# Biases of the recurrence and router: into the PSUM banks by ScalarE instead of TensorE, from step 25 on

## The chip, the core and the metric

The program runs on one core of one Trainium2 chip. The metric is the device time of one execution in microseconds. The kernel before took 238.72 us (median of 3 runs, 238.48 to 239.91).

## The reference

The inputs are x (128 sequences of 64 steps, 256 features), an initial state `cond_1024` (128x256), the weights of a recurrent layer, of a router over 8 experts, and of the 8 experts (256x256 each).

```
xW = x @ Wx + b                              # for every step
h(t+1) = tanh(h(t) @ Wh + xW(t))             # 64 steps, h(0) = cond_1024
logits = hs @ router_w.T + router_b          # 8 per token
w = max(softmax(logits)); e = argmax(logits) # top-1 routing
out = x + w * (hs @ expert_w[e].T + expert_b[e])
```

## The kernel before, in words

128 sequences lie on the 128 partitions, so a step t of the recurrence handles 128 tokens. Its pre-activation is built in one of three PSUM banks, `acc[t % 3]`, 264 columns wide: 256 for the state and 8 for the router's logits of the token before. Every product in single precision is made from two halves (`_hi`, `_lo`), so a product of 256x256 takes six matmuls with 128 contraction rows each.

While the recurrence runs, finished tokens are sorted by expert: each is written to a row of `sorted_rows` in HBM (one indirect DMA on GpSimd for each step, `scatter_rows`, L393), and 128 sorted rows at a time are loaded back as a tile (`load_tile` on SyncE, L315), transposed, multiplied by their expert's matrix and written to the output (`scatter_result`, L403). There are 71 tiles in 9 rounds; a table made on VectorE tells for each round which rows and which matrix. Tile q is multiplied in step `STEP[q]` (lines 76 to 80): tiles 0 to 4 in steps 22 to 26, none in 27 and 28, and one in every step from 29 to 86. The recurrence ends with step 63.

Nothing is planned at run time: each engine has one list of instructions written out by these loops, and semaphores tie the lists together. The order on TensorE in a step t with a tile is (lines 875 to 911): `turn_h(t)`, two transposes of h after `tanh(t)`; `turn` of the coming tile; `project_end(t+2)`, three matmuls of x; `project_begin(t+3)`, the bias matmul and three matmuls of x; in some steps `table`; `recur_high(t+1)`, four matmuls that need `hh`; in the last step before a round `entries`, which loads the round's table into registers (L290); `recur_low(t+1)`, two matmuls that need `hl` and after which `tanh(t+1)` may start; `product`, the tile's seven matmuls; in every fourth step `rank`. In a step without a tile `project_begin(t+3)` stands behind `recur_low(t+1)`.

The bias matmul multiplies a matrix with two rows of ones, `two_ones`, by `b_parts`, in whose two rows the bias lies as a high and a low part. It is the first of its bank's group and starts it:

```
if t >= NA:
    pe.wait_ge(h_ready, t - NA + 1)
    if t > NA:
        pe.wait_ge(lg_ready, t - NA)
mm(a[:, 0:HW], two_ones[:, :], b_parts[:, :], start=True)
```

ScalarE's list in a step: `tanh(t)` (L450), `store_logits(t-1)` (L454), `h_high(t)` (two casts into `hh`, L459), `tile_high` (L489), every other step `x_high` (L443), and small pieces such as `exps`. In steps 3 to 17 it also makes `we_hi` of the experts' matrices (L465), which come by one load of 2 MB (L325). VectorE makes `hl` (L553), the tiles' results (L689), the choice of the expert and the tables.

Of the kernel before, what the change touches and what calls it, by code (L numbers as in the profile page):

```python
# [13 lines left out]
P = 128  # L14
T = 64
# [3 lines left out]
HW = D + E  # L19
# [56 lines left out]
STEP = []  # L76
# [3 lines left out]
TILE_AT = {s: q for q, s in enumerate(STEP)}  # L80
# [5 lines left out]
for _u in range(3, T // 2):  # L86
    X_HIGH[2 * _u - 5 if _u % 2 else 2 * _u - 6] = _u
    X_LOW[2 * _u - 4 if _u % 2 else 2 * _u - 5] = _u

RB = 14  # L90
RO = 8
RP = 3
XP = 3
NA = 3


def rnn_moe_kernel(nc, xT, x, cT, Wx, WhR, b2, weT, be, out):
    ctx = ExitStack()
    with ctx:
        def sb(name, shape, dt=F32):  # L100
            return ctx.enter_context(nc.sbuf_tensor(name, shape, dt))
# [4 lines left out]
        def sem(name):  # L106
            return ctx.enter_context(nc.semaphore(name))
# [8 lines left out]
        whr = sb("whr", [P, KC, HW])  # L116
        whr_hi = sb("whr_hi", [P, KC, HW], F32R)
        whr_lo = sb("whr_lo", [P, KC, HW], F32R)
        bias2 = sb("bias2", [2, HW])
        bias_hi = sb("bias_hi", [2, HW], F32R)  # L120
        b_parts = sb("b_parts", [P, HW], F32R)
        two_ones = sb("two_ones", [P, P], F32R)
# [61 lines left out]

        ring = sb("ring", [P, RB * RW])
        tile_in = [ring[:, i * RW:(i + 1) * RW] for i in range(RB)]
        we = ring[:, 0:KC * E * D].rearrange("p (k m) -> p k m", k=KC)
# [7 lines left out]
        acc = [ps(f"acc{i}", [P, 512]) for i in range(NA)]  # L195
# [30 lines left out]
        b_hi_ready = sem("b_hi_ready")  # L226
        b_lo_ready = sem("b_lo_ready")
        b_ready = sem("b_ready")
        we_hi_ready = sem("we_hi_ready")
        we_ready = sem("we_ready")  # L230
        be_hi_ready = sem("be_hi_ready")
# [7 lines left out]
        h_ready = sem("h_ready")  # L239
        lg_ready = sem("lg_ready")  # L240
# [17 lines left out]

        t_in = [sem(f"t_in{i}") for i in range(RB)]
        t_tr = sem("t_tr")  # L260
# [34 lines left out]
        def _(sp):  # L295
# [26 lines left out]
            load_rows(0)  # L322
            load_group(2)
            sp.dma_start(be2, be).then_inc(be_in, 16)
            sp.dma_start(we, weT.rearrange("p (k m) -> p k m", k=KC)).then_inc(we_in, 16)  # L325
            load_rows(1)
            load_rows(2)
# [93 lines left out]
        def _(act):  # L421
# [30 lines left out]
            def store_logits(t):  # L452
                act.wait_ge(pre_ready, t + 2)
                nc.scalar.copy(logit[:, t, :], acc[(t + 1) % NA][:, D:HW]).then_inc(lg_ready, 1)  # L454

            def h_high(t):
                for k in range(KC):
                    act.wait_ge(tr_ready, KC * t + k + 1)
                    nc.scalar.copy(hh[:, k, :], hTp[k][:, 0:P]).then_inc(hi_ready, 1)  # L459
# [33 lines left out]
            for t in range(LAST):  # L493
                if t < T:
                    tanh(t)
                if 1 <= t <= T:
                    store_logits(t - 1)
                if t < T:
                    h_high(t)
                q = TILE_AT.get(t + 1)  # L500
                if q is not None:
                    tile_high(q)
                if t in X_HIGH:
                    x_high(X_HIGH[t])
                if t - 1 in CHOOSE and t < T:
                    exps(CHOOSE[t - 1])
                if 3 <= t < 17 and t % 4 in (3, 0):
                    experts_high((t - 3 + 1) // 2 if t % 4 == 0 else (t - 3) // 2)
                if 2 <= t < 18 and t % 4 == 2:
                    bias_high((t - 2) // 4)  # L510
                if 4 <= t < 20 and t % 4 == 0:
                    bias_row((t - 4) // 4)
                if t == T:
                    exps(CHOOSE[T])
# [223 lines left out]
        def _(pe):  # L738
            def mm(out_, lhsT, rhs, start=False, stop=False):
                return nc.tensor.matmul(out_, lhsT, rhs, start=start, stop=stop, skip_group_check=True)  # L740

            def project_begin(t):
                a, u, cols = acc[t % NA], t // 2, slice(t % 2 * P, (t % 2 + 1) * P)
                if t >= NA:

                    pe.wait_ge(h_ready, t - NA + 1)
                    if t > NA:
                        pe.wait_ge(lg_ready, t - NA)
                mm(a[:, 0:HW], two_ones[:, :], b_parts[:, :], start=True)
                pe.wait_ge(xhi_ready, u)  # L750
                mm(a[:, 0:D], x_hi[u % XP][:, 0, cols], wx_hi[:, 0, :])
                mm(a[:, 0:D], x_hi[u % XP][:, 0, cols], wx_lo[:, 0, :])
                mm(a[:, 0:D], x_hi[u % XP][:, 1, cols], wx_hi[:, 1, :])
# [10 lines left out]
            def recur_high(t):  # L764

                n = slice(0, HW) if t < T else slice(D, HW)
                a = acc[t % NA][:, n]
                if t == T:
                    pe.wait_ge(lg_ready, T - NA)
                    mm(a, two_ones[:, :], b_parts[:, n], start=True)  # L770
                for k in range(KC):
                    pe.wait_ge(hi_ready, KC * (t - 1) + k + 1)
                    mm(a, hh[:, k, :], whr_hi[:, k, n])
                    mm(a, hh[:, k, :], whr_lo[:, k, n])
# [171 lines left out]
```

## Time and profile before

| What | Value |
|---|---|
| median of 3 runs | 238.72 us |
| profiled execution | 241.62 us, span of its trace 239.7 us |
| mean granted TensorE clock | 0.961 |
| TensorE matmul, busy | 215.5 us, 90% |
| VectorE, busy | 167.7 us, 70% |
| GpSimd, busy | 139.1 us, 58% |
| ScalarE, busy | 107.1 us, 45% |
| HBM traffic over the span | 282 GB/s |

A busy share is the time in which an engine had at least one instruction in work. Matmuls overlap one another, so the length of one is longer than its distance to the next. The chain of waits starts at the last instruction and goes back at each step to what released it. A timeline lists instructions with their start, their length and, in brackets, how long the engine was idle before and what ended it.

### The profile page before, as it was taken

How to read it: one execution, taken by the hardware profiler on the slowest of the kernel's cores; microseconds unless marked ns; L12 is line 12 of the kernel's file. 1: busy time of each engine (PE TensorE's matmuls, PEld its weight loads, DVE VectorE, ACT ScalarE, POOL GpSimd, SP SyncE). 2: the span in 40 equal slices, each digit the busy share in tenths (PEclk: the TensorE clock that was granted, in tenths of full speed). 3: DMA queues.
4: the chain of work that ended last, by engine and by line, in shares of the span. 5: the costliest groups of instructions: out<-in, count | busy, mean ns of one | idle time of the engine just before them, and what ended most of it. 6: DMA issues, size and time to landing. Idle time of an engine off the chain costs nothing.

```text
span 239.7 us, 5829 instructions
## 1 busy us (share of the span) xinstructions
PE 215.5 (90%) x1748; PEld 201.7 (84%) x1748; DVE 167.7 (70%) x721; ACT 107.1 (45%) x396; POOL 139.1 (58%) x168
## 2 busy tenths in 40 slices
PE   7899999999998999999999999999996989699700
PEld 3688889788998999999999999999986878599700
DVE  1557787885886688668867876788789876389700
ACT  2577778655544535353535463534351122133200
POOL 8000544615757375757675757575757777667750
PEclk9999999999999999999999999999997699799975
DMA  6999998869979988999899989648966469995210
GB/s 198 419 376 384 392 369 269 274 208 286 358 268 320 362 257 321 296 400 285 288 283 401 292 283 320 271 182 262 365 211 248 180 212 353 356 316 181 78 53 0
DMA packets 31669, 66.98 MB, mean 279 GB/s; under 512 B 4241, under 2 KB 13077, under 8 KB 31510
## 3 DMA queue, kind: packets, MB, share of 16 engines
q1 hardware_dynamic: 22692, 40.52, 52.4%
q0 software_dynamic: 8528, 25.70, 27.9%
q10 hardware_dynamic: 420, 0.40, 0.5%
q8 instruction: 15, 0.25, 0.4%
q14 instruction: 14, 0.11, 0.2%
HBM read 38.75 MB, written 28.77 MB: 282 GB/s over the span
## 4 chain that ended last, share of the span: by engine, by line
PE 72%; DMA 7%; POOL 6%; issue 5%; DVE 3%; SPq 2%; ACT 1%; ACTq 1%; DVEq 0%; POOLq 0%
PE acc L740 44%; PE py L740 14%; PE hTp L787 7%; PE tTp L827 4%; POOL out L403 4%; DMA ring<-sorted_rows 3%; POOL sorted_rows L393 3%; DMA bias<-b 2%; PE prk L740 2%; DMA sorted_rows<-rows,slot 1%; SPq L315 1%; DMA out<-tile_out,tile_id 1%; PE hTp L827 1%; DVE hl L553 1%; SPq L290 1%
## 5 line engine op out<-in xcount | busy, mean ns | idle before, releaser
L393 POOL DMA_INDIRECT sorted_rows<-rows,slot x64 | 63.3, 990 | 61.9 <-DVE slot L607 47.0
L403 POOL DMA_INDIRECT out<-tile_out,ring x55 | 54.5, 991 | 25.1 <-DVE tile_out L689 15.4
L450 ACT ACTIVATE rows<-acc 128x256 f32<-128x256 f32 x64 | 24.6, 384 | 48.0 <-PE acc L740 48.0
L553 DVE TENSOR_TENSOR hl<-hTp,hh 128x128 fp32r<-128x128 f32 x128 | 31.0, 284 | 16.8 <-ACT hh L459 16.2
L459 ACT CAST hh<-hTp 128x128 fp32r<-128x128 f32 x128 | 27.8, 269 | 31.4 <-PE hTp L787 31.4
L689 DVE SCALAR_TENSOR_TENSOR tile_out<-py,ring 128x256 f32<-128x256 f32 x52 | 25.1, 484 | 23.8 <-PE py L740 23.6
L740 PE MATMUL acc<-wx_lo,x_hi 128*128 128x256 f32 x124 | 40.0, 322 | 0.0
L740 PE MATMUL acc<-whr_hi,hh 128*128 128x264 f32 (+1 forms) x128 | 36.9, 308 | 0.0
L740 PE MATMUL acc<-whr_lo,hh 128*128 128x264 f32 (+1 forms) x128 | 33.9, 285 | 0.0
L740 PE MATMUL acc<-wx_hi,x_hi 128*128 128x256 f32 x124 | 31.9, 280 | 0.0
L740 PE MATMUL acc<-whr_hi,hl 128*128 128x264 f32 (+1 forms) x128 | 26.7, 290 | 2.0 <-issue 1.6
L740 PE MATMUL py<-we_hi,hs_hi 128*128 x104 | 27.9, 290 | 0.0
L740 PE MATMUL py<-we_lo,hs_hi 128*128 x104 | 27.7, 289 | 0.0
L740 PEld LDWEIGHTS acc<-whr_hi,hh 128*128 128x128 f32 x128 | 24.2, 189 | 2.4 <-ACT hh L459 0.3
L787 PE MATMUL hTp<-ident,rows 128*128 128x128 f32 x128 | 25.8, 284 | 0.1
L740 PE MATMUL acc<-wx_hi,x_lo 128*128 128x256 f32 x124 | 24.7, 281 | 0.0
L489 ACT CAST hs_hi<-tTp 128x256 fp32r<-128x256 f32 x52 | 19.8, 381 | 10.6 <-PE tTp L827 10.6
L740 PEld LDWEIGHTS acc<-whr_lo,hh 128*128 128x128 f32 x128 | 24.1, 188 | 0.0
L740 PEld LDWEIGHTS acc<-wx_lo,x_hi 128*128 128x128 f32 x124 | 23.4, 189 | 0.0
L740 PEld LDWEIGHTS acc<-wx_hi,x_hi 128*128 128x128 f32 x124 | 23.4, 188 | 0.0
L740 PEld LDWEIGHTS acc<-whr_hi,hl 128*128 128x128 f32 x128 | 19.9, 189 | 3.2 <-issue 2.2
L677 DVE TENSOR_TENSOR hs_lo<-tTp,hs_hi 128x256 fp32r<-128x256 f32 x52 | 21.8, 420 | 0.8
(126 smaller groups left out, 508.2 us busy)
## 6 DMA issues: line engine op xcount, KB each, us to landing
ring<-sorted_rows SPq DMA_DIRECT2D x71, 264.0 KB, 5.0
rows<-x SPq DMA_DIRECT2D x16, 512.0 KB, 8.9
xg<-xT SPq DMA_DIRECT2D x15, 512.0 KB, 5.6
sorted_rows<-filler SPq DMA_DIRECT2D x8, 264.0 KB, 9.2
ring<-weT SPq DMA_DIRECT2D x1, 2048.0 KB, 11.9
sorted_rows<-rows,slot POOLq DMA_INDIRECT x64, 5.5
out<-tile_out,ring POOLq DMA_INDIRECT x55, 5.1
xg<-xT SPq DMA_DIRECT2D x1, 384.0 KB
```

Of the source, the lines that this page charges most:

```text
L290: return nc.values_load_multi_w_load_instructions(tab[row:row + 1, COLS[j] + lo:COLS[j] + hi], engines=[eng.engine], min_val=0, max_val=mo ...
L393: pool.indirect_dma_start(out=srt[:, :], out_offset=bass.IndirectOffsetOnAxis(ap=slot[:, t:t + 1], axis=0), in_=rows[v][:, s, :], in_offse ...
L403: pool.indirect_dma_start(out=out_rows, out_offset=bass.IndirectOffsetOnAxis(ap=index, axis=0), in_=tile_out[q % RO][:, :], in_offset=None ...
L450: nc.scalar.activation(rows[v][:, s, 0:D], acc[t % NA][:, 0:D], ACT.Tanh).then_inc(h_ready, 1)
L459: nc.scalar.copy(hh[:, k, :], hTp[k][:, 0:P]).then_inc(hi_ready, 1)
L489: nc.scalar.copy(hs_hi[q % RP][:, :, :].rearrange("p k n -> p (k n)"), turned[q][:, 0:D]).then_inc(t_hi, 1)
L553: V.tensor_tensor(hl[:, k, :], hTp[k][:, 0:P], hh[:, k, :].bitcast(F32), ALU.subtract).then_inc(lo_ready, 1)
L677: V.tensor_tensor(hs_lo[q % RP][:, :, :].rearrange("p k n -> p (k n)"), turned[q][:, 0:D], hs_hi[q % RP][:, :, :].rearrange("p k n -> p (k ...
L689: V.scalar_tensor_tensor(out=tile_out[q % RO][:, :], in0=made[q][:, 0:D], scalar=tile_in[q % RB][:, COL_W:COL_W + 1], in1=tile_in[q % RB][ ...
L740: return nc.tensor.matmul(out_, lhsT, rhs, start=start, stop=stop, skip_group_check=True)
L787: nc.tensor.transpose(hTp[k][:, 0:P], rows[v][:, s, k * P:(k + 1) * P], ident[:, :]).then_inc(tr_ready, 1)
L827: last = nc.tensor.transpose(turned[q][:, k * P:(k + 1) * P], tile_in[q % RB][:, k * P:(k + 1) * P], ident[:, :])
```

## The change

For the steps from `SEEDED` = 25 to 64 ScalarE copies the bias into the bank, and the group's matmuls add to it; up to step 24 TensorE's bias matmul stays. The bias comes as a new input of 128 equal rows (135 KB), loaded by one more DMA on SyncE ahead of the experts' matrices. The copy for step t+3 goes to the bank that `tanh(t)` and `store_logits(t-1)` have just read; in a step with a tile it stands between `store_logits(t-1)` and `h_high(t)` on ScalarE, in a step without one behind `h_high(t)`. TensorE's `project_begin` waits for the copy instead of the two reads. (HW is 264, NA is 3, T is 64.)

```diff
+SEEDED = STEP[0] + 3
...
             sp.dma_start(be2, be).then_inc(be_in, 16)
+            sp.dma_start(bias[:, :], b_all).then_inc(b_all_in, 16)
             sp.dma_start(we, weT.rearrange("p (k m) -> p k m", k=KC)).then_inc(we_in, 16)
...
+            def seed(t):
+
+                if t == SEEDED:
+                    act.wait_ge(b_all_in, 16)
+
+                act.wait_ge(h_ready, t - NA + 1)
+                act.wait_ge(lg_ready, t - NA)
+                nc.scalar.copy(acc[t % NA][:, 0:HW], bias[:, :]).then_inc(seeded, 1)
...
                     store_logits(t - 1)
+                if t in TILE_AT and SEEDED <= t + NA <= T:
+                    seed(t + NA)
                 if t < T:
                     h_high(t)
+                if t not in TILE_AT and SEEDED <= t + NA <= T:
+                    seed(t + NA)
...
             def project_begin(t):
-                if t >= NA:
-
-                    pe.wait_ge(h_ready, t - NA + 1)
-                    if t > NA:
-                        pe.wait_ge(lg_ready, t - NA)
-                mm(a[:, 0:HW], two_ones[:, :], b_parts[:, :], start=True)
+                if t >= SEEDED:
+                    pe.wait_ge(seeded, t - SEEDED + 1)
+                else:
+                    if t >= NA:
+
+                        pe.wait_ge(h_ready, t - NA + 1)
+                        if t > NA:
+                            pe.wait_ge(lg_ready, t - NA)
+                    mm(a[:, 0:HW], two_ones[:, :], b_parts[:, :], start=True)
...
                 if t == T:
-                    pe.wait_ge(lg_ready, T - NA)
-                    mm(a, two_ones[:, :], b_parts[:, n], start=True)
+                    pe.wait_ge(seeded, T - SEEDED + 1)
```

## Rows read from the trace of the kernel before

**Rows 1.** The page: the span, and the chain that ended last by engine and line.

```profile
span 239.7 us, 5829 instructions
...
PE 72%; DMA 7%; POOL 6%; issue 5%; DVE 3%; SPq 2%; ACT 1%; ACTq 1%; DVEq 0%; POOLq 0%
```

**Rows 2.** Busy time by engine from tanh of step 22 to tanh of step 61.

```profile
58.96:173.07 114.11, 112.62 (x999) 111.05 (x998) 86.46 (x395) 54.76 (x220) 74.12 (x76) 1.00 0.90 307
```

**Rows 3.** Timeline of TensorE, step 37: start us, length us, engine, line, operation, tiles.

```profile
103.11 0.42 PE L787 MATMUL hTp<-ident,rows 128*128 128x128 f32 x2
...
103.95 0.28 PE L740 MATMUL acc<-b_parts,two_ones 128*128 128x264 f32 x1
104.07 0.28 PE L740 MATMUL acc<-wx_hi,x_hi 128*128 128x256 f32 x1
...
104.42 0.28 PE L740 MATMUL acc<-whr_hi,hh 128*128 128x264 f32 x1
...
104.91 0.41 PE L740 MATMUL acc<-whr_hi,hl 128*128 128x264 f32 x2
...
105.96 0.38 PE L787 MATMUL hTp<-ident,rows 128*128 128x128 f32 x2
```

**Rows 4.** Timeline of ScalarE, steps 37 and 38.

```profile
103.46 0.43 ACT L459 CAST hh<-hTp 128x128 fp32r<-128x128 f32 x2 [0.77 <-PE hTp L787]
...
105.36 0.39 ACT L450 ACTIVATE rows<-acc 128x256 f32<-128x256 f32 x1 [0.54 <-PE acc L740]
105.64 0.16 ACT L454 COPY logit<-acc 128x8 f32<-128x8 f32 x1
106.27 0.43 ACT L459 CAST hh<-hTp 128x128 fp32r<-128x128 f32 x2 [0.47 <-PE hTp L787]
```

**Rows 5.** Timeline of VectorE, step 37.

```profile
103.76 0.49 DVE L553 TENSOR_TENSOR hl<-hTp,hh 128x128 fp32r<-128x128 f32 x2
```

**Rows 6.** Timeline of TensorE, end of step 27 and step 28.

```profile
75.88 0.44 PE L787 MATMUL hTp<-ident,rows 128*128 128x128 f32 x2
...
76.72 0.28 PE L740 MATMUL acc<-whr_hi,hh 128*128 128x264 f32 x1
```

**Rows 7.** Timeline of ScalarE, step 28.

```profile
75.44 0.39 ACT L450 ACTIVATE rows<-acc 128x256 f32<-128x256 f32 x1 [0.98 <-PE acc L740]
...
76.25 0.43 ACT L459 CAST hh<-hTp 128x128 fp32r<-128x128 f32 x2 [0.36 <-PE hTp L787]
```

**Rows 8.** Timeline of TensorE, step 36.

```profile
99.76 0.38 PE L827 MATMUL tTp<-ident,ring 128*128 128x128 f32 x2
...
101.17 0.29 PE L740 MATMUL acc<-whr_lo,hh 128*128 128x264 f32 x1
...
101.73 0.48 PE L740 MATMUL acc<-whr_hi,hl 128*128 128x264 f32 x2 [0.27 <-issue]
```

**Rows 9.** Line L290 in step 36: ns min/median/max, first and last start us.

```profile
L290 PEldq TENSOR_LOAD <-tab x1: 1342/1342/1342, 100.3 to 100.3; - x1
```

**Rows 10.** Groups of instructions by line, shapes apart: busy us, mean ns of one.

```profile
L740 PE MATMUL acc<-b_parts,two_ones 128*128 128x264 f32 x63 | 18.3, 290 | 0.0
...
L431 ACT CAST bias_hi<-bias 2x264 fp32r<-2x264 f32 x1 | 0.4, 410 | 2.2 <-DMA bias<-b 2.2
```

**Rows 11.** Timeline of ScalarE, end of step 3 and step 4.

```profile
16.88 0.64 ACT L465 CAST we_hi<-ring 128x512 fp32r<-128x512 f32 x1
17.92 0.38 ACT L450 ACTIVATE rows<-acc 128x256 f32<-128x256 f32 x1 [0.41 <-PE acc L740]
```

**Rows 12.** Timeline of SyncE: the loads of the experts' biases and matrices.

```profile
4.22 0.38 SPq L324 DMA_DIRECT2D ring<-be  x1
4.65 0.82 SPq L325 DMA_DIRECT2D ring<-weT  x1
```

**Rows 13.** DMA issues by line: KB each, median us from issue to landing.

```profile
ring<-sorted_rows SPq DMA_DIRECT2D x71, 264.0 KB, 5.0
...
ring<-weT SPq DMA_DIRECT2D x1, 2048.0 KB, 11.9
```

**Rows 14.** Timeline of SyncE: first tile loads of the round that starts in step 37.

```profile
93.45 2.42 SPq L315 DMA_DIRECT2D ring<-sorted_rows  x3
```

**Rows 15.** Timeline of GpSimd, steps 60 and 61.

```profile
174.74 0.98 POOL L403 DMA_INDIRECT out<-tile_out,ring  x1 [0.91 <-DVE tile_out L689]
176.73 0.96 POOL L393 DMA_INDIRECT sorted_rows<-rows,slot  x1 [1.00 <-DVE slot L607]
```

More of the change, by code:

```diff
@@ L94, with rnn_moe_kernel @@
 NA = 3
-def rnn_moe_kernel(nc, xT, x, cT, Wx, WhR, b2, weT, be, out):
+def rnn_moe_kernel(nc, xT, x, cT, Wx, WhR, b2, b_all, weT, be, out):
     ctx = ExitStack()
@@ L118, in rnn_moe_kernel @@
         whr_lo = sb("whr_lo", [P, KC, HW], F32R)
+        bias = sb("bias", [P, HW])
         bias2 = sb("bias2", [2, HW])
@@ L228, in rnn_moe_kernel @@
         b_ready = sem("b_ready")
+        b_all_in = sem("b_all_in")
+        seeded = sem("seeded")
         we_hi_ready = sem("we_hi_ready")
@@ L926, in twice @@
         return np.ascontiguousarray(np.broadcast_to(a, (2, a.shape[1])))
+    bias = np.concatenate([np.asarray(L0_cond_b).reshape(-1), np.asarray(L0_ffn_router_b).reshape(-1)])
     x = np.ascontiguousarray(x)
@@ L935 @@
         "WhR": chunks(np.concatenate([np.asarray(L0_cond_Wh), np.asarray(L0_ffn_router_w).T], axis=1)),
-        "b2": twice(np.concatenate([np.asarray(L0_cond_b).reshape(-1), np.asarray(L0_ffn_router_b).reshape(-1)])),
+        "b2": twice(bias),
+        "b_all": np.ascontiguousarray(np.broadcast_to(bias.reshape(1, -1), (P, HW))),
         "weT": chunks(np.asarray(L0_ffn_expert_w).transpose(2, 0, 1).reshape(D, E * D)),
```

## Prediction

> **What bounds the kernel now.** I read the page first, for the chain that ended last. It lies on TensorE for 72% of the 239.7 us span, and no other engine has a tenth [rows 1]. Then the busy times of the stretch that the change touches, from tanh of step 22 to tanh of step 61 [rows 2]: TensorE's matmuls cover 112.62 of its 114.11 us, ScalarE is busy 54.76, VectorE 86.46, GpSimd 74.12, and the clock is granted in full (1.00, the 2.4 GHz level). So 39 steps take 2.93 us each, and TensorE is idle for about 0.04 us in one of them. Third, the timelines of one step, engine by engine, to see whether TensorE is busy because it has that much to do, or because its waits happen to end just in time. In step 37 the matmuls follow each other without a gap [rows 3], while ScalarE waits 0.54 us ahead of tanh and 0.47 us ahead of the casts into hh [rows 4]. TensorE's list is the bound, and one matmul less in it should shorten the step by its slot, as long as every input that comes after it still arrives early enough.
>
> **What is removed.** Steps 22 to 60 each hold one bias matmul, that of step t+3: 39 of the 63 with 264 columns. Its length of 290 ns [rows 10] is not its price, since matmuls overlap: the next one starts 0.12 us after it (103.95 to 104.07) [rows 3]. So 39 x 0.12 = 4.7 us at most. The bias matmul of step 64 has 8 columns and stands in step 63, where the state no longer waits for TensorE's list; I count nothing for it.
>
> On the same slot a page of notes sets another price. The Trainium skill, TensorE: Matmul & The Clock Gate, section Back-to-back issue gap, gives for a stream of weight loads and matmuls about 81 ns at 128 columns and 131 ns at 512; between them 264 columns would cost an estimated 99 ns, and the 35 slots that I count below 3.5 us instead of 4.2. The trace does not agree: it has 0.12 us, and I go by the trace.
>
> **Where the slot is not won.** In the steps before a round's first tile TensorE's sequencer loads the table between recur_high and recur_low. In step 36 this load starts at 100.3, when the last of hh is written, and takes 1.34 us; recur_low starts at 101.73, 0.56 us after the last matmul of recur_high instead of 0.12 [rows 8, 9]. There recur_low comes a fixed time after hh, and hh a fixed time after the transposes of h, so a bias matmul less between them leaves only a longer gap. The same holds in steps 44 and 52, while in step 60 only four entries are loaded and nothing waits. That takes 3 slots away. Steps 27 and 28 have no tile, and the bias matmul stands behind recur_low, in the shadow of tanh. In step 28 the transposes start 0.44 us after tanh starts, which is tanh and a hand-over, so step 27's slot is lost [rows 6, 7]. Step 28's is won nearly in full, because a rank follows it. In all 39 - 4 = 35 slots, 35 x 0.12 = **4.2 us**.
>
> **What keeps the 35.** Behind the removed slot, hh and hl must come 0.12 us earlier relative to TensorE. In step 37 recur_high starts 0.96 us after the casts into hh start [rows 3, 4]; where it really waits for them, in step 28, that is 0.47 us [rows 6, 7]. So there is 0.49 us to spare, 0.37 after the change. hl is done at 104.25 [rows 5], 0.66 us ahead of recur_low at 104.91 [rows 3]; 0.54 remain. The wait ahead of the next transposes is tighter, 105.96 against a start of tanh at 105.36, 0.60 where 0.44 is the least [rows 3, 4, 6, 7]. But between recur_low and those transposes stand only the tile's product and rank, which don't change, so this wait stays as it is.
>
> **What is added on ScalarE.** 40 copies of 128x264. The trace has no such copy from SBUF to PSUM. The nearest row is the cast of 264 columns from SBUF, 0.41 us [rows 10]. Below it is tanh with 256 columns, 0.39 [rows 4], and above it the cast of 512 columns, 0.64 [rows 11]. I take 0.41, the row of the same width. The two waits in front of it are for ScalarE's own tanh and logits copy. In step 38 the logits are copied by 105.80 and hh's casts start at 106.27, when the transposes are done [rows 4]. A copy of 0.41 ends by 106.21, before they could start anyway. At 0.64 it ends at 106.44, and hh is 0.17 us late, within the 0.37 to spare; only in steps 36, 44 and 52, where the table load follows hh, would 3 x 0.17 = 0.5 us be lost. Cheaper than 0.41 gains nothing. Behind the copy on ScalarE's list stand hh, the tile's cast, x_high and the next tanh, which has 0.54 us of idle time before it [rows 4], 0.42 after the change. Who waits for the copy itself is project_begin, where the bias matmul stood: 0.84 us after the transposes start (103.11 to 103.95) [rows 3], so at 106.80 in step 38 and 0.36 us or more after the copy is done. TensorE's two waits become one; nothing is counted for that.
>
> **The new load.** One more DMA of 135 KB on SyncE's queue, in front of the experts' matrices. The load before it takes 0.43 us from its issue to the next (4.22 to 4.65), so I move everything behind it by that much [rows 12]. The matrices land 11.9 us after 4.65, at 16.55 [rows 13], then at about 16.98; ScalarE uses them at 16.88 [rows 11], so it may lose 0.10 us, which the 0.41 us of idle time before the next tanh hides [rows 11]. It costs nothing, and if the landing were 0.5 us later still it would cost that once, 0.1 to 0.2 us. The other loads behind it are used in later steps.
>
> **What comes after step 61.** The rest of the time is the last scatters, their landing, the last loads and 16 tiles. GpSimd is idle for 1.00 us before the rows of steps 56 to 59 [rows 15], so it starts on them when they are ready, and the whole tail moves forward by what the steps before have won.
>
> **The sum.** The profiled execution took 241.62 us, a span of 239.7 and 1.9 around it; less 4.2 it would be 237.4. It stands 2.9 us above the median of the runs, 238.72, and as the trace doesn't tell where these lie and the 4.2 are counted in slots, I take them from the median as they are: **234.5 us**.
>
> **Rivals.** *Data late.* The first tile of a round is loaded at 93.45, lands by the median of all tile loads 5.0 us later, at 98.45, and is transposed at 99.76 [rows 8, 13, 14]; 1.3 us are to spare. The work before that load (scatter, its landing, the table) takes fixed time, while the eight steps of a round lose up to 0.96 us, and the queues carry the same bytes in less time: the 0.90 share at 307 GB/s [rows 2] becomes 0.90 x 114.11 / 109.9 = 0.93. If loads came 0.5 us late in each of the four rounds that start in steps 29 to 53, 2 us go back: 236.5. For it speaks the high share; against it that no tile waits in this stretch now. Chance 0.13.
>
> *No gain.* The loop tanh, transposes, hh, hl, recur_low could be the true bound, with TensorE's work only filling it. The 0.16 us at the transposes speak for it, the 0.49 and 0.66 us at hh and hl against it. Then the slot turns into idle time everywhere as in step 27, and the time is 238.7. Chance 0.09.
>
> *Slower.* The copy into PSUM holds ScalarE much longer than its like, because it waits until the engine's own writes are seen or because writing to a bank costs more. It decides from a length of 0.47 + 0.49 = 0.96 us: from there hh is later than TensorE's work of today. At 1.1 us each of the 39 steps is 0.14 us longer, 5.5 us, which gives 244. No copy or cast of ScalarE in these rows is longer than 0.64 us. Chance 0.06.
>
> **How the numbers follow.** My forecast has 0.72: 234.5, between 233.5 (all 39 slots at 0.12 and 0.5 us for the spread of runs) and 235.3 (3.4 us won: the copy at its upper bound, and the load's 0.2). The range of 8 in 10 reaches into the first rival, to 236.8. A difference of 1%, 2.4 us, is about what can be told from none. Faster by more than that: the forecast and half of the first rival, 0.78; within it: the other half and the second rival, 0.16; slower 0.06.
>
> **What will show it.** Right: 24 bias matmuls of 264 columns instead of 63; 40 copies into acc at about 0.4 us; in a step like 37, 0.12 us less from transposes to recur_high and casts into hh still 0.5 us or less after the logits; recur_low in steps 36, 44 and 52 no earlier after hh; tanh of step 61 about 4.2 us sooner and the distance from there to the end the same. Wrong: TensorE waiting for ScalarE ahead of recur_high (the third rival), for loads of tiles (the first), or a gap at the old slot without a shorter step (the second).

## The result, and the profile after

The changed kernel takes 236.02 us, the median of five runs (235.88 to 238.00); the kernel before, run beside it, takes 239.72 (238.48 to 240.52). The ratio is 0.988, with a 95% interval of 0.984 to 0.992. A second comparison of the same two kernels, below, gives 0.982 (0.978 to 0.986). The forecast was a gain of 4.2 us; the medians differ by 3.7 and 4.2. The ratios are not taken from these medians: 0.988 of 239.72 is a gain of 2.9 us (2.0 to 3.7), and 0.982 of 239.64 one of 4.3 (3.3 to 5.3). So the forecast gain lies outside the first interval and inside the second. The forecast time of 234.5 is 1.5 us too low: 1.0 of that is the kernel before, which stands at 239.72 here and not at 238.72, and 0.5 is gain that the first comparison does not show.

The profiled execution of the changed kernel took 238.00 us, the longest of its five runs; that has to be kept in mind for all rows of it. First its page: the span, the busy time of each engine, and the chain that ended last.

```profile
span 236.3 us, 5831 instructions
...
PE 211.5 (90%) x1708; PEld 198.2 (84%) x1708; DVE 167.5 (71%) x721; ACT 122.1 (52%) x436; POOL 142.8 (60%) x168
...
PE 81%; DVE 6%; DMA 4%; issue 2%; POOL 2%; ACT 1%; ACTq 0%; DVEq 0%; POOLq 0%
```

TensorE is still the engine of the chain, 81% of it against 72% [rows 1]. The next row answers to [rows 2]: busy time by engine from tanh of step 22 to tanh of step 61 (start and end us, length, then TensorE's matmuls, its weight loads, VectorE, ScalarE, GpSimd, and last the granted clock, the DMA share and GB/s).

```profile
60.91:170.08 109.17, 107.98 (x960) 106.24 (x959) 86.33 (x394) 69.33 (x259) 77.42 (x75) 1.00 0.91 313
```

The stretch is 109.17 us long instead of 114.11. TensorE has 39 matmuls and 4.64 us of busy time less, ScalarE 39 instructions and 14.57 us more. Both numbers are what the change says it does; ScalarE, at 64% of the stretch, has room for it. The groups by line say it once more (line, engine, operation, count: duration in ns least/median/most, first and last start):

```profile
L760 PE MATMUL acc<-b_parts,two_ones x25: 281/283/782, 8.3 to 60.7; 128*128 128x264 f32 x24, 128*128 128x256 f32 x1
...
L470 ACT COPY acc<-bias x40: 382/383/404, 61.5 to 170.6; 128x264 f32<-128x264 f32 x40
```

Of the 63 bias matmuls with 264 columns [rows 10] 24 are left, and 40 copies of 0.38 us stand on ScalarE. Now one step, to set beside [rows 3]: TensorE's timeline in step 37.

```profile
103.14 0.42 PE L809 MATMUL hTp<-ident,rows 128*128 128x128 f32 x2
...
103.73 0.40 PE L760 MATMUL acc<-wx_hi,x_lo 128*128 128x256 f32 x2
103.96 0.28 PE L760 MATMUL acc<-wx_hi,x_hi 128*128 128x256 f32 x1
...
104.32 0.28 PE L760 MATMUL acc<-whr_hi,hh 128*128 128x264 f32 x1
...
104.81 0.41 PE L760 MATMUL acc<-whr_hi,hl 128*128 128x264 f32 x2
...
105.87 0.38 PE L809 MATMUL hTp<-ident,rows 128*128 128x128 f32 x2
```

ScalarE in steps 37 and 38, beside [rows 4]:

```profile
103.48 0.43 ACT L475 CAST hh<-hTp 128x128 fp32r<-128x128 f32 x2 [0.33 <-PE hTp L809]
...
105.25 0.39 ACT L457 ACTIVATE rows<-acc 128x256 f32<-128x256 f32 x1 [0.42 <-PE acc L760]
105.53 0.16 ACT L461 COPY logit<-acc 128x8 f32<-128x8 f32 x1
105.78 0.38 ACT L470 COPY acc<-bias 128x264 f32<-128x264 f32 x1
106.18 0.43 ACT L475 CAST hh<-hTp 128x128 fp32r<-128x128 f32 x2
```

And VectorE, beside [rows 5]:

```profile
103.78 0.49 DVE L573 TENSOR_TENSOR hl<-hTp,hh 128x128 fp32r<-128x128 f32 x2
```

The first projection with wx_hi and x_hi starts 0.82 us after the transposes (103.14 to 103.96) instead of 0.96, the bias matmul that stood at 0.84 is gone, and the step from transposes to transposes is 2.73 us instead of 2.85. The casts into hh come without idle time behind the copy, which ends at 106.16. They start 0.31 us after the transposes (105.87 to 106.18), as before (105.96 to 106.27).

What does not fit at a glance are the two ends of the program. Before step 2 the changed kernel is later: its tanh of step 2 starts at 15.45 us and that of the kernel before at 13.59. And from tanh of step 61 to the end of the span it takes 66.2 us (170.08 to 236.3), against 66.7 in the kernel before: nothing is lost there by these two profiles, but other runs will show that this pair misleads. The difference of the spans, 3.5 us before rounding, is 1.9 lost ahead of step 2, 4.9 won from there to step 61, and 0.5 won behind it.

### The profile page after: what moved, and what is told of

Read it like the earlier page. It is cut to its first block, busy times and chain, and to the rows that moved or that the text cites. A ratio compares the mean times of both kernels' runs of the same rounds, so it can differ in the third digit from the quotient of the medians.

```text
span 236.3 us, 5831 instructions
## 1 busy us (share of the span) xinstructions
PE 211.5 (90%) x1708; PEld 198.2 (84%) x1708; DVE 167.5 (71%) x721; ACT 122.1 (52%) x436; POOL 142.8 (60%) x168
## 4 chain that ended last, share of the span: by engine, by line
PE 81%; DVE 6%; DMA 4%; issue 2%; POOL 2%; ACT 1%; ACTq 0%; DVEq 0%; POOLq 0%
PE acc L760 47%; PE py L760 18%; PE hTp L809 7%; PE tTp L849 5%; DMA whr<-WhR 2%; PE prk L760 2%; POOL out L410 2%; PE hTp L849 2%; DVE hs_lo L697 1%; DVE tile_out L709 1%; DMA out<-tile_out,tile_id 1%; DVE hl L573 1%; ACT hs_hi L505 1%; ACT hh L475 0%; DVE scan L647 0%
## 5 line engine op out<-in xcount | busy, mean ns | idle before, releaser
L400 POOL DMA_INDIRECT sorted_rows<-rows,slot x64 | 67.0, 1046 | 60.7 <-DVE slot L627 43.3
L573 DVE TENSOR_TENSOR hl<-hTp,hh 128x128 fp32r<-128x128 f32 x128 | 31.0, 284 | 18.1 <-ACT hh L475 17.5
L475 ACT CAST hh<-hTp 128x128 fp32r<-128x128 f32 x128 | 27.8, 269 | 15.5 <-PE hTp L809 15.3
L760 PE MATMUL py<-we_hi,hs_hi 128*128 x104 | 27.4, 286 | 0.0
L760 PE MATMUL py<-we_lo,hs_hi 128*128 x104 | 27.2, 284 | 0.0
L697 DVE TENSOR_TENSOR hs_lo<-tTp,hs_hi 128x256 fp32r<-128x256 f32 x52 | 21.8, 419 | 1.2 <-ACT hs_hi L505 0.5
```

The costliest lines, as they stand in the source:

```text
L400: pool.indirect_dma_start(out=srt[:, :], out_offset=bass.IndirectOffsetOnAxis(ap=slot[:, t:t + 1], axis=0), in_=rows[v][:, s, :], in_offse ...
L573: V.tensor_tensor(hl[:, k, :], hTp[k][:, 0:P], hh[:, k, :].bitcast(F32), ALU.subtract).then_inc(lo_ready, 1)
L697: V.tensor_tensor(hs_lo[q % RP][:, :, :].rearrange("p k n -> p (k n)"), turned[q][:, 0:D], hs_hi[q % RP][:, :, :].rearrange("p k n -> p (k ...
```

## The experiments

Three theories were tested. **Slot:** a step is shorter by 0.12 us because TensorE has one matmul less, and ScalarE's copies are hidden. **Copies:** the gain has to do with what ScalarE does, or the copies cost something that the slots pay for. **Ends:** part of the gain is given back outside the steps, at the start (the new load) or in the tail.

**The changed kernel again**, unchanged, beside the next three on one chip.

> The changed kernel as it is, once more. Slot theory (one matmul's slot of 0.12 us less in each of the steps 22 to 60, nothing lost for ScalarE's copy): from tanh of step 21 to tanh of step 61 about 4.5 to 5 us shorter than in the profile before (117.1 us there). At the start the profile of the changed kernel lost 1.85 us against that of before, since the load of WhR landed at 7.39 us instead of 5.78 and TensorE waited 1.87 us for it. If the new bias load is the cause (theory L), WhR lands after 7 us here too, tanh of step 2 starts at 15.2 or later (13.59 before), and the time is 0.985 to 0.990 of before. If it is chance of the start (theory C), WhR may land near 5.8 and tanh of step 2 start near 13.6; the time is then 0.978 to 0.984 in most rounds.

Measured: 235.40 us (234.54 to 237.60) against 239.64, ratio 0.982 (0.978 to 0.986). Its tanh of step 2 is at 13.51, so the late start of the first profile does not belong to the kernel. From tanh 21 to tanh 61 it takes 113.28 us, 3.8 less than before, where 4.5 to 5 were expected. From tanh 22 to tanh 61 it takes 109.67 us, and from tanh 61 to the end 66.1.

**The slot kept.** The copies stay, and a matmul of the same shape with zero weights goes where the bias matmul stood.

```diff
 if t >= SEEDED:
     pe.wait_ge(seeded, t - SEEDED + 1)
+    mm(a[:, 0:HW], no_ones[:, :], b_parts[:, :])
```

> The changed kernel with a matmul of the same shape put back where the bias matmul stood in steps 22 to 60; its stationary matrix is zero, so it adds nothing to what ScalarE has copied. Everything else of the change stays: the load, the copies, the waits. Slot theory: steps as long as before (step 39 2.82 us, not 2.69), tanh of step 21 to tanh of step 61 about 117 us, and the time that of before or up to 2 us more if the load costs at the start. If instead the gain comes from the waits that project_begin no longer has, or from the order on ScalarE, it stays near the changed kernel's time.

Measured: 239.58 us, ratio 0.999 (0.996 to 1.002). All of the gain is gone though ScalarE still does 40 copies. The timeline of TensorE in one of its steps, and its row for the stretch from tanh 22 to tanh 61:

```profile
109.39 0.40 PE L763 MATMUL acc<-wx_hi,x_lo 128*128 128x256 f32 x2
109.63 0.28 PE L763 MATMUL acc<-b_parts,no_ones 128*128 128x264 f32 x1
109.75 0.28 PE L763 MATMUL acc<-wx_hi,x_hi 128*128 128x256 f32 x1
```

```profile
59.22:172.49 113.27, 112.37 (x999) 110.93 (x998) 86.53 (x393) 69.35 (x259) 73.51 (x76) 1.00 0.91 308
```

The zero matmul takes its 0.12 us (109.63 to 109.75), and the stretch is nearly as long as before: 113.27 us, where the kernel before has 114.11 and the changed kernel 109.17. Step 39 takes 2.89 us, in the kernel before 2.88, in the changed kernel 2.77. This tells the first two theories apart: the slot is the gain, and 40 copies cost nothing that the time shows.

**The load alone.** The kernel before, with the new bias load and nothing that uses it.

```diff
 sp.dma_start(be2, be).then_inc(be_in, 16)
+sp.dma_start(bias[:, :], b_all).then_inc(b_all_in, 16)
 sp.dma_start(we, weT.rearrange("p (k m) -> p k m", k=KC)).then_inc(we_in, 16)
...
+if t == 10:
+    sp.wait_ge(b_all_in, 16)
```

> The kernel before with the new bias load alone, at the place where the change has it; all 63 bias matmuls stay on TensorE and nothing reads the loaded tile. Theory L: 1 to 2 us slower than before, WhR landing after 7 us. Theory C: the same as before within 0.5 us.

Measured: 240.06 us, ratio 1.000 (0.998 to 1.003). The load costs nothing that the time shows; by the interval that is 0.8 us at most.

**The load later.** The changed kernel, with the bias load in SyncE's loop at step 10.

```diff
-sp.dma_start(bias[:, :], b_all).then_inc(b_all_in, 16)
 sp.dma_start(we, weT.rearrange("p (k m) -> p k m", k=KC)).then_inc(we_in, 16)
...
+if t == 10:
+    sp.dma_start(bias[:, :], b_all).then_inc(b_all_in, 16)
```

> The changed kernel with the new bias load taken out of the start and issued in SyncE's loop at step 10, some 12 steps before it is used; nothing else differs. Theory L: WhR lands near 5.8 us again, tanh of step 2 starts near 13.6, and the time is 1 to 2 us below the changed kernel as it is, some 0.980 of before. Theory C: the same time as the changed kernel within 0.5 us, and the start as often late as there.

Measured: 236.70 us, ratio 0.988 (0.984 to 0.991), not faster than with the early load; it is 0.7 and 1.3 us above the changed kernel's two medians, where 0.5 at most was expected. Its start shows what happened in the first profile of the changed kernel. TensorE's timeline there, changed kernel first, then this one:

```profile
4.75 0.81 PE L760 MATMUL acc<-wx,xg 128*128 128x256 f32 x3
7.44 1.43 PE L760 MATMUL acc<-whr,h 128*128 128x256 f32 x4 [1.87 <-DMA whr<-WhR]
```

```profile
4.78 1.19 PE L761 MATMUL acc<-wx,xg 128*128 128x256 f32 x3
7.74 1.13 PE L761 MATMUL acc<-whr,h 128*128 128x256 f32 x4 [1.78 <-DMA whr<-WhR]
```

and the stretch behind it by engine, with the granted clock as the third number from the end, in the same order:

```profile
7.40:9.40 2.00, 1.96 (x7) 1.75 (x8) 1.95 (x4) 0.95 (x3) 0.00 (x0) 0.68 1.03 372
9.40:11.40 2.00, 2.00 (x7) 1.64 (x7) 0.40 (x1) 0.10 (x1) 0.00 (x0) 0.50 1.17 472
```

```profile
7.40:9.40 2.00, 1.66 (x9) 1.50 (x10) 1.64 (x3) 1.17 (x3) 0.00 (x0) 1.00 1.04 365
9.40:11.40 2.00, 2.00 (x16) 1.85 (x15) 1.19 (x4) 0.81 (x4) 0.00 (x0) 1.00 1.07 440
```

In both TensorE waits for the load of WhR, and in both that load is late: it lands at 7.39 and 7.70, in the kernel before at 5.78. It was issued ahead of the bias load, and is late without it too. In one profile the granted clock then fell to 0.50, the 1.2 GHz level, and tanh of step 2 came at 15.45; in the other it stayed at 1.00, and tanh came at 14.11. Over all twelve profiles of this document the load lands between 5.45 and 7.70 us, latest in this run, where the bias load is not ahead of the experts' matrices; and in the other eleven the clock stays at 1.00 there. So the bias load is not the cause, and what made WhR late stayed open. The late start explains why the first profile is 2 us above the median of its runs.

**Copies doubled.** Each copy is preceded by one of the same width into a spare tile in SBUF.

```diff
+nc.scalar.copy(spare[:, :], bias[:, :])
 nc.scalar.copy(acc[t % NA][:, 0:HW], bias[:, :]).then_inc(seeded, 1)
```

> The changed kernel with ScalarE doing each copy twice, first into a spare tile in SBUF and then into the bank; nothing else differs. By the prediction hh has 0.37 us to spare in a step with a tile. The second copy holds hh back by some 0.25 to 0.3 us, which is within that: steps such as 39 stay at 2.69 us, only the steps with a table load (28, 36, 44, 52) get up to 0.3 us longer, and the time rises by at most 1 us against the changed kernel. If ScalarE is already at its limit, every step gets longer by 0.2 us or more, 8 us in all.

Measured: 238.37 us, ratio 0.993 (0.990 to 0.997), more than was expected. ScalarE in its step 38:

```profile
105.23 0.41 ACT L471 COPY spare<-bias 128x264 f32<-128x264 f32 x1
105.56 0.37 ACT L472 COPY acc<-bias 128x264 f32<-128x264 f32 x1
105.87 0.42 ACT L477 CAST hh<-hTp 128x128 fp32r<-128x128 f32 x2
```

The transposes started at 105.32, so hh is 0.55 us behind them instead of 0.31. The ordinary steps hide this: step 39 takes 2.75 us from tanh to tanh (107.40 to 110.15), in the changed kernel 2.77 (107.94 to 110.71). The steps ahead of a round do not: steps 28, 36, 44 and 52 take 3.38, 3.70, 4.07 and 3.87 us, in the changed kernel 2.80, 3.11, 3.10 and 2.65. The delay of hh gives 0.24 of that in each, as recur_low follows hh and the table load there; the rest goes with longer table loads (1.49 us in step 36, against 1.18). Why these are longer stayed open, and the profiled execution, at 241.24 us, is itself 2.9 us above the median of its runs.

**The table load split.** TensorE's load of eight table entries ahead of a round is split into two of four, each ahead of recur_high, in the last two steps before the round.

```diff
+for early in (1, 0):
+    first = TILE_AT.get(t + 1 + early)
+    if first is not None and first in FIRST:
+        j = ROUND_OF[first]
+        n = FIRST[j + 1] - FIRST[j]
+        half = n if n < 8 or j == FINAL else n // 2
+        if early and j < FINAL:
+            pe.wait_ge(tab_ready, j + 1)
+            upcoming = entries(pe, 1, j, 0, half, (E - 1) * D)
...
+        elif not early and half < n:
+            upcoming = upcoming + entries(pe, 1, j, half, n, (E - 1) * D)
 if t < T:
     recur_high(t + 1)
-if coming is not None and coming in FIRST:
...
```

> The changed kernel with TensorE's table loads moved: each round of eight is read in two halves of four, in the last two steps before the round, ahead of recur_high instead of behind it, so that the sequencer reads while matmuls are still queued. Table theory (recur_low in steps 28, 36, 44 and 52 comes a fixed time after hh because of the load): from tanh to tanh these four steps take about 2.65 to 2.8 us instead of 3.0 to 3.4, and the time falls by 1 to 1.7 us against the changed kernel. If something else holds recur_low there, they stay at 3.0 or more.

Measured: 234.10 us (233.52 to 235.83) against 239.95, ratio 0.977 (0.973 to 0.981): the best version here. The table loads of TensorE's sequencer, changed kernel first (count: ns least/median/most, first and last start):

```profile
L296 PEldq TENSOR_LOAD <-tab x9: 339/1140/1572, 59.4 to 202.2; - x9
```

```profile
L296 PEldq TENSOR_LOAD <-tab x14: 329/399/1687, 54.3 to 200.1; - x14
```

One load is half as big as before, and the two of a round take 0.74 to 1.12 us together, hardly less than a whole one; what changed is that they stand ahead of recur_high, so that recur_low no longer comes right behind them. Steps 28, 36, 44 and 52 take 2.21, 2.81, 2.64 and 2.70 us, where 2.65 to 2.8 were expected. From tanh 22 to tanh 61 it takes 108.24 us (108.19 in the last run below, which has the split too), and the five kernels without the slot and with whole loads and single copies 109.4 on average (changed 109.17, again 109.67, load later 108.40, and two runs below, 110.49 and 109.16). That is 1.2 us: the steps ahead of a round, 60 among them, are 1.7 us shorter together, and step 29, where TensorE waits for VectorE instead, is some 0.5 us longer. The prediction's reading that recur_low follows the load holds. Whether the halving or the earlier place does it, the run does not tell. The very first load is not split but moved two steps forward, and wins nothing: tanh 2 to tanh 22 takes 45.68 us, in the changed kernel 45.46.

**From step 8 on.** The copies start with the bank of step 8 instead of 25.

```diff
-SEEDED = STEP[0] + 3
+SEEDED = 8
```

> The changed kernel with ScalarE's copies from step 8 on instead of 25 (17 more copies, 17 fewer bias matmuls, all in steps without a tile). By the reading of step 27 such steps are bound by tanh and the matmul stood in its shadow: steps 6 to 20 stay at 2.15 to 2.17 us (42.3 us from tanh of step 2 to tanh of step 21) and the time stays that of the changed kernel within 1 us, apart from where the instruction fetches fall. If a removed slot counts everywhere, the stretch gets 17 x 0.12 = 2.0 us shorter.

Measured: 236.66 us, ratio 0.985 (0.981 to 0.990). No more is won, though 17 more bias matmuls are gone: from tanh 2 to tanh 21 TensorE is busy 40.47 us where the kernel before has 41.87, but the stretch takes 43.76 where that has 42.36 and 42.3 were expected. ScalarE's timeline in step 6 tells why:

```profile
22.62 0.39 ACT L457 ACTIVATE rows<-acc 128x256 f32<-128x256 f32 x1
...
23.74 0.40 ACT L470 COPY acc<-bias 128x264 f32<-128x264 f32 x1
24.05 0.63 ACT L450 CAST x_hi<-xg 128x512 fp32r<-128x512 f32 x1
24.57 0.61 ACT L489 CAST be_hi<-ring 2x512 fp32r<-2x512 f32 x1
25.09 0.37 ACT L457 ACTIVATE rows<-acc 128x256 f32<-128x256 f32 x1
```

The experts' casts stand in these steps too, and with the copy among them ScalarE goes from tanh to tanh with no idle time but that for the transposes. The step takes 2.47 us where the kernel before has 2.18; steps 6, 8, 10 and 12 are like that. Where the copy is not covered it costs its 0.3 us, and a slot on TensorE is worth nothing where tanh, transposes and hh set the step.

**The instruction fetch.** These runs go after the tail. In every profile the first tile load that comes behind the last scatter of rows is issued at one of two distances from tanh of step 61:

| kernel | 16 KB fetch after tanh 61, us | first of the last loads after tanh 61 | end of span after tanh 61 |
|---|---|---|---|
| before | 11.6 | 20.9 | 66.7 |
| load alone | 11.5 | 21.0 | 65.0 |
| slot kept | 15.3 | 20.7 | 64.9 |
| changed | 18.1 | 21.9 | 66.2 |
| changed, again | 19.2 | 21.9 | 66.1 |
| load later | 19.1 | 21.8 | 65.6 |

The queue that carries TensorE's instructions moves 16 KB at a time, as one packet. Fewer instructions on TensorE mean that each fetch comes later in the program, and in the changed kernel one comes among the packets of the last two scatters of rows. The GB/s in a window of 5 us around them, cut into 40 equal slices, with the row of that queue, changed kernel first and then the one with the slot kept, placed alike against GpSimd's issue of the last of the two scatters:

```profile
GB/s 426 33 0 0 0 0 0 0 203 401 473 372 406 270 34 66 0 0 203 270 473 338 406 304 68 34 34 34 34 394 393 263 34 33 0 33 0 0 0 229
...
q8 instruction: 1, 0.02, 1.7%
```

```profile
GB/s 360 66 66 0 0 33 0 0 202 304 473 406 372 372 68 0 0 0 34 473 372 439 338 439 68 0 0 0 0 328 426 295 0 0 0 0 0 118 152 152
```

Each hump is one scatter. In the lower row the second one ends, and there is nothing until the third begins. In the upper row it goes on at 34 GB/s through the pause, which is one packet of 4.2 KB in a slice of 0.125 us: it reads as one DMA engine that still has packets, while the others are done. The 1.7% of 16 engines over 5 us are 1.4 us of one engine, the fetch. The load that needs the scattered rows is issued when the last of them is written. GpSimd's issue of the last scatter and SyncE's first load behind it, changed kernel and then the one with the slot kept:

```profile
187.82 0.96 POOL L400 DMA_INDIRECT sorted_rows<-rows,slot  x1 [0.30 <-issue]
...
191.98 2.95 SPq L321 DMA_DIRECT2D ring<-sorted_rows  x6
```

```profile
190.23 0.96 POOL L402 DMA_INDIRECT sorted_rows<-rows,slot  x1 [0.30 <-issue]
...
193.15 2.95 SPq L323 DMA_DIRECT2D ring<-sorted_rows  x6
```

From the scatter to the load it is 4.16 us in the one and 2.92 in the other. To test it, small matmuls whose results are not used move the fetch. In the changed kernel two in each of the steps 0 to 19 bring it forward, from 18.1 to 13.8 us after tanh 61. In the kernel before four in each bring forward the next one, from 30.1 to 18.0 us, to where the changed kernel has its own.

```diff
+if t < 20:
+    for n in range(2):
+        mm(py[:, 0:8], ones[:, :], ones[:, 0:8], start=True, stop=True)
```

> The changed kernel with 40 tiny bf16 matmuls (8 columns, into the bank py, which is unused then) added to TensorE's list, two in each of the steps 0 to 19, where TensorE waits for tanh anyway. They put back the 80 instructions (weight load and matmul) that the change takes out of TensorE's list, so what comes later in the list stands again at the place where it stood. In three profiles of changed kernels a 16 KB instruction fetch runs 18.1 to 19.2 us after tanh of step 61, among the packets of the last two scatters, the first of the last tile loads is issued at 21.8 to 21.9, and the program ends 65.6 to 66.2 after that tanh; in two profiles with the matmuls on TensorE the fetch is at 11.5 and 15.3, the load at 20.7 to 21.0 and the end at 64.9 to 65.0. Fetch theory: the fetch moves to 11 to 16 us after tanh of step 61, the load to about 20.8, the end to about 65.0, and the time falls by some 1 us against the changed kernel, to 0.976 to 0.981 of before. If the later scatters come from the shorter recurrence itself (more bytes in less time), the end stays near 66 and the time at 0.982 to 0.988.

> The kernel before, all bias matmuls on TensorE and no copies, with 80 tiny bf16 matmuls (8 columns, into the bank py, unused then) added to TensorE's list, four in each of the steps 0 to 19. They move every later instruction of the list back by 160 places, so that the 16 KB instruction fetches of the tail come earlier in the program: the one that ran 30 us after tanh of step 61 should now run some 18 to 21 us after it, among or just behind the last scatters. Fetch theory: if it runs between 18 and 20, the first of the last tile loads goes out at 21.8 or later after that tanh (20.7 to 21.0 in two profiles of kernels with the matmuls on TensorE) and the program ends at about 66 (65.0 there); if it runs later than 20.3 the load stays near 20.9. If the shorter recurrence is what delays the scatters, they stay at 20.9 and 65.0 wherever the fetch runs. The added matmuls may lengthen steps 1 to 20 by up to 0.06 us each; the time is 1.000 to 1.010 of before.

Measured: in the changed kernel the fetch is at 13.8 us after tanh 61, the first of the last loads at 20.9, the end at 64.9; the time is 235.94, ratio 0.984 (0.980 to 0.988). In the kernel before, with the fetch at 18.0, the load is at 21.7 and the end at 65.3; the time is 241.75, ratio 1.008 (1.005 to 1.012). SyncE's first load in each, with tanh of step 61 at 170.80 and at 174.53:

```profile
191.72 2.93 SPq L321 DMA_DIRECT2D ring<-sorted_rows  x6
```

```profile
196.24 2.92 SPq L315 DMA_DIRECT2D ring<-sorted_rows  x6
```

So the place of the fetch sets the place of the load, in both directions and by about 1 us; this is shown. The run from step 8 on agrees: its fetch is at 20.4, behind the scatters, and its load at 20.9. What of it reaches the end is less clear. Among the profiles with the late load (changed, changed again, load later, table split, and the kernel before with its fetch late) the tail is 65.6 us on average (65.0 to 66.2), among those with the early one (load alone, slot kept, changed with its fetch moved, from step 8 on, and the next run) 65.0 (64.9 to 65.3): 0.6 us. The kernel before is left out of that, since its tail lost time to a late tile, shown below, and so is the run with doubled copies, with a late load and a tail of 67.7; with both the means would be 66.0 and 65.3. In the profile of the changed kernel the granted clock is 0.50 until 22.4 us after tanh 61, in the second one until 18.2, so that some of its 66.2 may be the clock.

The timed runs do not show the 0.6. The changed kernel with its fetch moved has 0.984, where 0.976 to 0.981 was expected; the changed kernel as it is has 0.988 and 0.982. The added matmuls cost 0.4 us there and 0.6 in the kernel before, in the first steps (tanh 2 to 21: 42.74 and 42.97, against 42.32 and 42.36 without them), and the stretch from tanh 21 to tanh 61 varies from run to run by more than that. The kernel before with its fetch late loses 1.9 us by the medians, of which the first steps explain 0.6; the rest stayed open. What the run with the fetch moved does show is that the gain is the slot and not the fetch: TensorE's list is about as long there as in the kernel before, and most of the gain is still there.

**Split and fetch.** The split table load and the two small matmuls together.

> The changed kernel with both repairs: the table loads in halves ahead of recur_high, and the 40 tiny matmuls in steps 0 to 19 that put TensorE's list back to its old places. With the halves alone the time was 0.977 of before, round steps 2.2 to 2.8 us, the first of the last loads at 22.3 after tanh of step 61. If the two add up, that load is at about 20.9 and the end near 64.5 instead of 65.0, while steps 1 to 20 cost 0.4 us more for the matmuls, as in the run with them alone: 0.973 to 0.978 of before, so hardly a difference that can be measured.

Measured: 235.10 us against 239.85, ratio 0.980 (0.975 to 0.985), where 0.973 to 0.978 was expected; its load is at 20.9 and its end at 64.9 after tanh 61, where 64.5 was. Moving the fetch adds nothing that can be measured to the split (0.977, 0.973 to 0.981).

## Why the prediction was right, and where it was not

**What bounds the kernel, and the slot.** Right, and shown by the kept slot. Four profiled executions with the 39 matmuls take 113.6 us on average from tanh 22 to tanh 61 (114.11 before, 113.12 load alone, 113.27 slot kept, 114.05 before with its fetch late). The five without them take 109.4 (listed above). The difference is 4.2 us, the forecast. Taken apart, it is closer in one part than in the other. The 34 steps from 22 to 60 that are not ahead of a round take 98.2 to 98.5 us with the matmuls and 94.2 to 94.6 without: 3.8 us, where the prediction has 33 slots there, 4.0. Step 27 takes 2.33 to 2.35 us with the slot and 2.33 without it, so its slot is not won, as predicted. The five steps ahead of a round give the other 0.4 us, but they vary by 2 us for another reason (under "Where it is not won"). That the total meets the forecast to the tenth is partly luck; the 3.8 is not. TensorE's busy time falls by 4.6 on average (112.5 to 107.9), 0.12 us for each of 39.

The page that spoke for another price is the Trainium skill, TensorE: Matmul & The Clock Gate, section Back-to-back issue gap: by it 35 slots would give an estimated 3.5 us. The traces do not agree; they have 0.12 us a slot and 4.2 us in the stretch.

**Where it is not won.** Right in kind. Step 36 of the changed kernel, TensorE's matmuls, its sequencer's load and ScalarE:

```profile
101.72 0.48 PE L760 MATMUL acc<-whr_hi,hl 128*128 128x264 f32 x2 [0.23 <-issue]
...
L296 PEldq TENSOR_LOAD <-tab x1: 1175/1175/1175, 100.5 to 100.5; - x1
...
100.01 0.43 ACT L475 CAST hh<-hTp 128x128 fp32r<-128x128 f32 x2
```

Here recur_low starts 1.71 us after the casts into hh; before it was 1.88 (99.85 to 101.73), and the difference is the load's own length, 1.18 us against 1.34 [rows 9]. What the prediction took as fixed is not: the loads of eight entries in steps 28, 36, 44 and 52 took 0.60 to 1.81 us in the runs with single copies, and these steps and step 60 together 13.8 to 15.9 us, with the slot (14.8 to 15.9) or without (13.8 to 15.9). That is a spread of 2 us that no edit made.

One reading is wrong. Step 60 loads eight entries like the others (the round that starts in step 61 has tiles 37 to 44); the round of four starts in step 69. In the profile before, step 60's load took 0.59 us and nothing waited, as the prediction says, but in the two profiles of the changed kernel it took 1.14 and 1.12 us and the step 3.08 and 3.05, against 2.99 before: there the slot was not won. At 0.92 us or less the step took 2.87 and the slot was won. This is one slot, 0.12 us.

**What keeps the slots.** Right to the hundredth where it can be read: recur_high starts 0.84 us after the casts into hh (103.48 to 104.32; forecast 0.96 less 0.12), hl is done 0.54 us ahead of recur_low (104.27 to 104.81; forecast 0.54), and tanh to transposes takes 0.62 (105.25 to 105.87; 0.60 before). The copies take 0.38 us, not 0.41. The cover that was named for them is used up, though: the copy starts 0.09 us behind the logits and not at once, and hh starts 0.02 us after the copy. The doubled copies show that the next 0.24 us are hidden in the ordinary steps by the slack at recur_high, and not in those ahead of a round.

**The new load.** Costs nothing that the time shows, as predicted, though its issue took more: the experts' matrices are issued at 5.49 and not 4.65, 0.84 us later where 0.43 was counted. SyncE in the changed kernel:

```profile
4.25 0.37 SPq L330 DMA_DIRECT2D ring<-be  x1
4.66 0.78 SPq L331 DMA_DIRECT2D bias<-b_all  x1
5.49 0.68 SPq L332 DMA_DIRECT2D ring<-weT  x1
```

**The step that failed**, as a mechanism, is the one on the tail: that all behind step 61 moves forward by what the steps have won. Its reason was that GpSimd starts on the scatters when the rows are ready. That holds: the last scatter is issued 17.74 us after tanh 61 in the changed kernel and in the one with the slot kept. But a load behind the scatters has another input, the DMA engines, and on one of them TensorE's own instructions arrive. Removing TensorE instructions moved that fetch onto the last scatters, and the load came 1.0 us later after tanh 61. How much of it reached the end is not shown: 0.6 us by the average of the profiles, nothing that the timed runs tell apart. 4.2 less 0.6 would be 3.6, which fits the 2.9 and 4.3 of the two comparisons without proving it.

The prediction's own test for this step, the same distance from tanh 61 to the end, was met by the first pair of profiles only because the kernel before lost time there in another way. Its TensorE waited for a late tile load (three loads took 7.0 to 7.5 us to land), its granted clock then was 0.50 from 207.3 to 210.6, and GpSimd, which else writes one tile's results every 1.29 us from about 32 us after tanh 61 to the end, stood still for 1.69 us:

```profile
205.99 0.44 PE L827 MATMUL hTp<-ident,ring 128*128 128x128 f32 x2 [1.09 <-DMA ring<-sorted_rows]
...
210.24 0.98 POOL L403 DMA_INDIRECT out<-tile_out,ring  x1 [1.69 <-DVE tile_out L689]
```

**The sum.** The larger part of the miss in the time is no mechanism but the first term of the sum, 238.72, the median of three runs. The kernel before took 239.72 beside the changed kernel and 239.64, 239.95 and 239.85 in the later comparisons: the term was 1.0 us too small, of the 1.5 us by which the forecast time is too low. The other 0.5 us is gain that was forecast and that the medians of the first comparison do not show (3.7 of 4.2). The lower bound of the gain, 3.4, is 0.1 off as well: 4.2 less 0.5 less 0.2 is 3.5.

**Rivals.** No tile load kept TensorE waiting between tanh 22 and tanh 61; no copy into a bank was longer than 0.41 us; the loop of tanh and hh is not the bound where tiles are computed, and is where none are (the start at step 8). The kept slot and the doubled copies speak against the last two; the first is seen in the timelines alone.

## What to carry to other kernels

An instruction in the list of the engine that bounds a stretch is worth the distance to the next start, not its length, and moving its work to an engine with idle time wins that distance as long as each wait behind it keeps some slack; read those slacks off one step before believing the sum. Take the time that a gain is subtracted from as seriously as the gain: a median of three runs was off by a quarter of it here. A gain counted in one stretch reaches the end only if nothing in the rest depends on where in the program something else happens: here the fetch of the instructions themselves. And what varies from run to run (register loads, a load at the start) can be as large as the gain, so read a stage from several profiles, not from one pair.

## What the runs showed of the hardware

- TensorE's instructions come as 16 KB packets: in one profile of the changed kernel there are 15 of them, 0.25 MB, and 16 in the kernel before with 160 more instructions in TensorE's list. Each takes 0.9 to 1.8 us. One that fell among the packets of a scatter made the load behind that scatter 1.0 us later, which reads as data packets waiting behind it on the same DMA engine. The Trainium skill, Runtime: NRT & Kernel Launch, section Instruction fetch mechanics, says that instructions are refilled in blocks of 16 KiB through a DMA queue, at a cost that is mostly hidden. The traces agree on the size; what was not hidden here is the cost to the data.
- A load of table entries into registers blocks TensorE's sequencer for a time that is not its size alone: eight entries took 0.59 to 1.86 us in the steps ahead of a round, four entries 0.33 to 0.78, and the sixteen of the last round 1.16 to 1.45 in the profiles with whole loads. In step 36 of the changed kernel recur_low starts 0.05 us after the load's end.
- After nearly the same idle time of TensorE at the start (1.87 and 1.78 us) the granted clock was 0.50 in one execution and 1.00 in the other, from 9.4 to 11.4 us.
- A ScalarE copy of 128x264 from SBUF into PSUM took 0.37 to 0.40 us, its like into SBUF 0.41 to 0.43: writing into the bank cost no more here.
